# First attention: choice of guards, copy of the lone row and normalising of a chunk's output stand later in VectorE's order

**Trace summary.** The page is one execution under the profiler, slowest core; times in us unless marked ns, Lnnn a source line. Parts: engine busy times, 40 slices in busy tenths (PEclk is TensorE's granted clock), DMA queues, the critical chain, the costliest instruction groups (busy, mean ns, idle before and its releaser), DMA issues. The chain is left out here.

```text
span 1814.1 us, 36640 instructions; the slowest of 8 cores (1799.7 to 1814.1 us)
## 1 busy us (share of the span) xinstructions
PE 1630.1 (90%) x13628; PEld 1032.0 (57%) x13628; DVE 1369.5 (75%) x2574; ACT 1128.9 (62%) x1937; POOL 1264.1 (70%) x1045
## 2 busy tenths in 40 slices
PE   5799999998996899999999999999997799999982
PEld 5688888887443444444444444444554366666651
DVE  4889999985678877777777777777205788888865
ACT  3354555563785577788888888888884444444441
POOL 0699999994341177788888888888992366666660
PEclk9899999997898999999999999999998799999995
DMA  8756666602121014232323232322002300000000
GB/s 255 247 163 177 184 184 185 180 12 70 47 94 42 13 48 128 83 105 84 103 86 102 87 101 89 99 91 74 1 1 54 90 1 1 1 1 1 1 1 11
DMA packets 49785, 149.67 MB, mean 82 GB/s; under 512 B 9877, under 2 KB 14037, under 8 KB 49350
## 3 DMA queue, kind: packets, MB, share of 16 engines
q1 hardware_dynamic: 48934, 145.72, 26.1%
q0 software_dynamic: 672, 1.61, 0.4%
HBM read 141.86 MB, written 0.26 MB: 78 GB/s over the span
## 5 line engine op out<-in xcount | busy, mean ns | idle before, releaser
L1125 POOL TENSOR_TENSOR ga_probs_lo<-ga_probs,ga_probs_hi 128x512 f16<-128x512 f32 x512 | 628.9, 1237 | 158.2 <-ACT ga_probs_hi L1276 143.8
L1144 DVE CUSTOM_DVE_ANT_0 ga_junk<-ga_pm,ga_nm 128x1024 bf16<-128x1024 f32 x256 | 311.7, 1218 | 119.9 <-PE ga_pm L1321 116.4
L405 POOL TENSOR_TENSOR gat_logits<-gat_logits,gat_nm 128x512 f32<-128x512 f32 x256 | 342.1, 1375 | 73.5 <-DVE gat_logits L443 73.5
L1276 ACT ACTIVATE ga_probs_hi<-ga_probs 128x512 f16<-128x512 f32 x512 | 322.5, 630 | 47.9 <-ACT ga_probs L1272 1.1
L1272 ACT ACTIVATE ga_probs<-ga_pt 128x512 f32<-128x512 f32 x512 | 299.6, 585 | 84.1 <-PE ga_pt L1368 81.5
L1670 POOL TENSOR_TENSOR sa_probs_lo<-sa_probs 128x1024 f16<-128x1024 f32 (+2 forms) x192 | 216.5, 1141 | 124.8 <-ACT sa_probs L1796 124.4
L523 PE MATMUL gat_po<-gat_V,gat_probs 128*128 128x129 f32 x2048 | 280.4, 286 | 13.3 <-ACT gat_probs L491 13.3
L491 ACT ACTIVATE gat_probs<-gat_logits,gat_f2s 128x512 f32<-128x512 f32 x256 | 184.7, 722 | 168.1 <-POOL gat_logits L405 161.2
L1796 ACT ACTIVATE sa_probs<-sa_pt 128x1024 f32<-128x1024 f32 (+15 forms) x256 | 159.6, 624 | 177.9 <-PE sa_pt L1741 176.4
L523 PEld LDWEIGHTS gat_po<-gat_V,gat_probs 128*128 128x128 f32 x2048 | 246.7, 193 | 34.3 <-ACT gat_probs L491 23.3
L1368 PEld LDWEIGHTS ga_pt<-identb,ga_nm 128*128 128x128 bf16 x2048 | 158.6, 97 | 123.4 <-issue 1.6
(11 more groups left out here) (362 smaller groups left out, 2806.5 us busy)
## 6 DMA issues: line engine op xcount, KB each, us to landing
gat_adj<-in_adjT SPq DMA_DIRECT2D x128, 512.0 KB, 4.2
ga_adj<-in_adj SPq DMA_DIRECT2D x128, 512.0 KB, 3.5
in2T<-in_inlayer2T SPq DMA_DIRECT2D x2, 1024.0 KB, 11.9
sa_KS<-sa_khi SPq DMA_DIRECT2D x16, 128.0 KB
sa_QS<-sa_qhi POOLq DMA_DIRECT2D x8, 128.0 KB, 3.8
sa_KS<-sa_klo SPq DMA_DIRECT2D x8, 128.0 KB
sa_causA<-in_causal_rows SPq DMA_DIRECT2D x1, 512.0 KB
sa_QS<-sa_qlo POOLq DMA_DIRECT2D x4, 128.0 KB, 4.2
```

Of the source, the lines that this page charges most:

```text
L405: pool.tensor_tensor(L[:, u % LS], L[:, u % LS], NM[:, c % 2, j], ALU.add).then_inc(masked, 1)
L1125: pool.tensor_tensor(Pl[:, n % HSL], Pr[:, n % PSL], Ph[:, n % HSL], ALU.subtract).then_inc(lows, 1)
L1144: dve.tensor_tensor_reduce(junk[:], pm[:, i % 2], NM[c % 2][:, q // 4, keys], 1.0, -2 * BIG, ALU.add, ALU.max, mx[:, c % 2, h, q // 4, q % ...
L1276: nc.scalar.activation(Ph[:, n % HSL], Pr[:, n % PSL], ACT.Copy).then_inc(highs, 1)
```

**Timings so far.**

| | before |
|---|---|
| time, median of 3 runs | 1812.77 us (1812.16 to 1831.24) |
| profiled execution | 1815.93 us, span 1814.1 us |
| cores of the profiled execution | 1799.7 to 1814.1 us |
| granted TensorE clock of the cores | 0.955 to 0.961 |
| first to last mask addition of the first attention | 59.9 to 419.0 us |

**Task.**

```python
def _L0_gnn_ref(inlayer, inlayer2, adj_mat, W, b, w1, b1, w2, b2):
    h = inlayer2 @ W.T + b
    f1 = h @ w1 + b1
    f2 = h @ w2 + b2
    logits = f1[:, None] + f2[None, :]
    bias_mat = NEG_BIG * (1.0 - (adj_mat > 0).astype(jnp.float32))
    coefs = jax.nn.softmax(jax.nn.leaky_relu(logits, LEAKY_SLOPE) + bias_mat, axis=-1)
    return coefs @ inlayer
...
x = x + _L0_gnn_ref(_layernorm(x, axis=-1), L0_gnn_inlayer2, adj, ...)   # x is 4096 x 128, adj 4096 x 4096
x = x + ...   # feed-forward, second attention, second feed-forward
```

**Modification.** In a chunk with a predecessor, "choose" moves from 9.5 to 6.5 units ahead of the chunk's start. VectorE's copy of the lone row moves from 2.2 units ahead of the start to 1.1 behind it. VectorE's normalising gets an entry of its own, "finish_out", 3.5 units behind TensorE's "finish", where both stood before. The statistics of the output move by two units. The places on TensorE and ScalarE stay, and no operation is added or dropped.

```diff
--- before.py
+++ after.py
@@ -354,7 +354,7 @@
     LAG = 4
     LEAD = 4
     U = NC * NT
-    STATS = 8
+    STATS = 10
     AHEAD = 5
     with ExitStack() as ctx:
         NM = g.masks
@@ -380,11 +380,11 @@
             plan = []
             for j in range(NT):
                 plan += [(j - LEAD, "logit", c, j), (j, "exp", c, j), (j + LAG, "values", c, j)]
-            plan += [(NT - 1 + LAG + 0.3, "finish", c, 0)]
+            plan += [(NT - 1 + LAG + 0.3, "finish", c, 0), (NT - 1 + LAG + 3.8, "finish_out", c, 0)]
             plan += [(NT - 1 + LAG + STATS, "stats", c, 0)]
             for q in range(QN):
                 plan += [(q * PJ - 42.5, "convert", c, q), (q * PJ - 42.5 + AHEAD + 0.5, "count", c, q)] if c >= 1 else []
-            plan += [(-9.5 if c else -11, "choose", c, 0), (-3.6 if c else -5.6, "spread", c, 0), (-3.9, "rows", c, 0), (0.2, "alone", c, 0), (-2.2, "alone_out", c, 0)]
+            plan += [(-6.5 if c else -11, "choose", c, 0), (-3.6 if c else -5.6, "spread", c, 0), (-3.9, "rows", c, 0), (0.2, "alone", c, 0), (1.1, "alone_out", c, 0)]
             return [(at_ + c * NT, *rest) for at_, *rest in plan]
 
         plan = sorted((p for c in range(NC) for p in chunk_plan(c)), key=lambda p: p[0])
@@ -469,7 +469,7 @@
                         choose(c)
                     elif what == "alone_out":
                         alone_out(c)
-                    elif what == "finish":
+                    elif what == "finish_out":
                         finish(c)
                     elif what == "stats":
                         dve.wait_ge(out_moved, (c + 1) * CT)
```

**Predicted.** GpSimd's 256 mask additions were taken to set the pace in the first attention, with VectorE nearly as full. Sum: 1812.8 + 9 (cost) - 3 (gain), about 1819 us, range 1808 to 1830 us.

**Effect.** Slower: a run takes 0.70% more time than it did.

| | before | after |
|---|---|---|
| median time | 1812.47 us | 1824.63 us |
| ratio, with 95% interval | | 1.0070 (1.0047 to 1.0093) |
| profiled execution, span | 1815.93 us, 1814.1 us | 1825.02 us, 1823.2 us |
| start of the first to start of the last mask addition, first attention | 59.9 to 419.0: 359.1 us | 58.4 to 427.2: 368.8 us |

The kernel is 12 us slower, 0.7%. The spans of the two profiled executions differ by 9.1 us, and the mask additions of the first attention alone by 9.7 us, so the loss lies there.

What follows compares the result with a forecast made beforehand.

Steps and rivals of the forecast that it cites:

- The path of the row: First attention's chunk boundaries: choice to ScalarE's row copy takes 5.2 us, against about 3.5 us of VectorE's conversions and logits between.
- Its size: VectorE's wait for the new chunk's row: about 1.7 us at each of seven boundaries, 12 us.
- What was to come back: Part of the 12 us, since conversions take 0.68 instead of 1.44 us while GpSimd is idle; 9 us counted.
- The gain of the other moves: First attention: VectorE's wait for the lone row goes, 5.6 us at most; TensorE may lag after it, so 3 us.
- GpSimd's 16.3 us of waits: GpSimd's waits for logits, 100 to 420 us, about 2.7 us at six boundaries; mere reordering can win no more.
- TensorE's longer wait: TensorE's wait for the choice grows from 2.5 to about 6.6 us; exponential and logit buffers should mostly hold it.
- The strongest way to the other side: First logit finds the row ready; only removed waits and a better filled GpSimd count: 1807 us. No chance of its own given.

**Why the prediction was right on the time, and why two of its terms were too small.**

The forecast was 1819 us in a range of 1808 to 1830 us, as 9 us of cost less 3 us of gain. The kernel took 1824.63 us, 12 us or 0.7% more than before. The main cause of that is the later choice of the guards: with it alone put back, and all else of the change kept, the kernel took 1802.92 us, 0.9941 of the kernel before; with it alone moved, 1842.73 us, 1.0157 of it.

**The path of the row: right in kind.** The first logit of a chunk needs a row that is made from the choice by TensorE and copied by ScalarE. The forecast was that too little of VectorE's work would stand between the choice and that logit. So it is: VectorE's wait for the row rose from 1.0 us in all to 21.6 us, one wait at each of the seven boundaries between chunks, and GpSimd, which sets the pace, waited 37.0 instead of 16.3 us for logits. With the rows made earlier in TensorE's order the wait fell to 11.0 us and the profiled execution took 1815.46 us, though TensorE waited longer for the choice, 46.7 us in all against 43.1 us.

**Its size: too small.** A wait of 1.7 us a boundary was forecast, 12 us in all, as a row that comes 5.2 us behind the choice less 3.5 us of VectorE's work in between. The wait was 3.1 us. Three things made it up. First, the 5.2 us were read at one boundary of the kernel before, and it was a quick one: over the first six the row came 4.7 to 6.7 us behind the choice, 5.6 us in the mean. Second, in the changed kernel it came after 5.9 to 6.7 us at these, 6.2 us in the mean. Third, the work in between, two conversions and two logits, took 3.1 us and not 3.5, since the second conversion took 1.21 us and not 1.44. (At the last boundary no conversion stands between, and the row came after 4.5 us.)

The second of these is TensorE's clock. Where it had waited 6.5 us for the choice, the granted clock was 0.62 over the next 6 us; one unit of products took 2.07 us, and the two groups of row products 1.92 and 1.40 us. But the clock was already low in the kernel before, where TensorE waits for the choice as well. At the boundary that the forecast read, behind 2.53 us of waiting:

```profile
194.78 2.07 PE L523 MATMUL gat_po<-gat_V,gat_probs 128*128 128x129 f32 x8
...
196.64 1.31 PE L504 MATMUL gat_pr<-ident,gat_m 128*128 128x128 f32 x8
...
197.79 1.06 PE L504 MATMUL gat_pl<-ident,gat_m 128*128 128x128 f32 x8
```

```profile
194.00:200.00 6.00, 5.62 (x49) 5.63 (x50) 6.00 (x12) 2.99 (x5) 4.95 (x4) 0.74 0.46 109
```

The number behind the five busy times is the granted clock, 0.74. The unit of products took 2.07 us there too; the row products took 1.31 and 1.06 us, as the clock rose again sooner. At five of the first six boundaries of the kernel before some of these products ran at the low pace. So the longer wait did not bring the low clock about, it made the low stretch longer. With TensorE kept busy by products that nobody uses, the row came after 3.9 us where the clock stayed at 1.00, quicker than before the change; over all boundaries the wait fell from 21.6 to 13.0 us and the kernel took 1815.53 us. The Trainium skill, "TensorE: Matmul & The Clock Gate", section "What's actually happening", says that "the default state is throttled, and activity releases the throttle"; the trace agrees, with 0.62 behind the idle stretch and 1.00 where the engine was kept busy.

**A term that was left out.** The forecast took GpSimd's loss to be VectorE's wait for the row. Comparing the whole change with the same kernel and the choice put back, VectorE's wait for the row is 21.6 - 1.0 = 20.6 us longer, but GpSimd's wait for logits is 37.0 - 12.3 = 24.7 us longer. The rest is that the choice now stands straight ahead of a conversion and not of a logit: GpSimd is idle for 2.18 us behind the choice, where it is 1.57 us with the choice put back, 0.6 us more at each of six boundaries.

**What was to come back: about right.** Of 12 us, 3 us were to come back, and 2.5 us did: the sum of the additions is 331.4 us with the late choice and 333.9 us without it. The stretch of the mask additions is 368.8 us instead of 346.9 us, 21.9 us longer, which is about 24.7 us of waiting less 2.5 us. The cost was 22 us and not 9 because the waiting was twice what was forecast.

**The gain of the other moves: right in sign, too small, and for another reason.** 3 us were forecast, for VectorE's wait for the lone row (5.6 us), and it was said that reordering could win no more than GpSimd's 16.3 us of waits. With the choice put back they win 11 us. The wait for the lone row did go, but GpSimd's waits fell only from 16.3 to 12.3 us. The rest lies in the additions themselves: their sum fell from 342.1 to 333.9 us. So the reasoning left out that the order also sets how long an addition takes. In the kernel before, behind the copy of the lone row GpSimd's queue is empty, and a conversion starts 0.5 us after the next addition:

```profile
204.05 0.68 DVE L451 COPY gat_erow<-gat_pl 1x512 f32<-1x512 f32 x1 [0.43 <-PE gat_pl L512]
...
205.98 0.67 DVE L603 TENSOR_SCALAR gat_nm<-gat_adj 128x1024 bf16<-128x1024 int32 x1
...
207.89 0.67 DVE L603 TENSOR_SCALAR gat_nm<-gat_adj 128x1024 bf16<-128x1024 int32 x1
```

```profile
205.47 2.20 POOL L405 TENSOR_TENSOR gat_logits<-gat_logits,gat_nm 128x512 f32<-128x512 f32 x1 [0.84 <-DVE gat_logits L443]
```

```profile
207.63 1.96 POOL L405 TENSOR_TENSOR gat_logits<-gat_logits,gat_nm 128x512 f32<-128x512 f32 x1
```

The lines are VectorE's copy of the lone row, two conversions (L603) behind it, and the two additions that ran beside these, of the kernel before. The conversions take 0.67 us and the additions 2.20 and 1.96 us. In the steady stretch the additions take 1.16 and 1.60 us in turn and the conversion 1.44 us. With the copy of the lone row alone moved no addition took over 1614 ns, the sum of the additions was 331.6 us, and the kernel took 1805.44 us (0.9958), although GpSimd still waited 17.0 us for logits. With the normalising alone moved GpSimd's waits fell to 12.3 us, but the additions over 1.7 us grew from 18 to 30 in number and the sum of all additions to 346.9 us, and the time stayed at 1812.94 us (1.0004). So the place of the copy is the cause of the gain. How it brings the long additions about is argued from the timeline and not shown; its wait for TensorE is not needed for it, since in the first chunk the copy (at 62.69 us) waited for nothing and six long additions followed all the same. The Trainium skill, "GPSIMD Engine Reference", section "Specifications", lists GpSimd's interfaces to SBUF as shared with VectorE, with contention for some of VectorE's instructions; that additions and conversions stretch each other is compatible with it, though no run here shows that the interfaces are the reason. Why the conversion runs at its full pace in one place and the addition loses the less in another is not settled by these runs.

**The sum.** The cost was put at 9 us and was 22 us, the gain at 3 us and was 11 us. The errors point in opposite directions, and it is luck that the total missed by only 6 us. That TensorE's longer wait would mostly be held by the buffers was right: ScalarE waited 10.5 us for TensorE's products after the change and 6.8 us before. The strongest way to the other side, a row that comes before VectorE needs it, did not happen at any boundary.

**What to carry to other kernels.**

Before a small operation is moved later in an engine's order, follow its result over the other engines to its next use in the same order, and count the work that is left in between; here two conversions and two logits (3.1 us) faced a path of 6.2 us. Read that path at every occurrence and not at one, as it varied from 4.7 to 6.7 us in the kernel before. Look as well at what comes straight behind the moved operation: a conversion in place of a logit left the pacing engine idle 0.6 us longer. Moving a copy well behind its producer won more than its wait, as the additions behind it became shorter. Moves that share one change should be priced and tried apart: here one costs 22 us and the rest gain 11 us. They also depend on each other: with the rest left out, the same one costs 29 us.

**What the runs showed of the hardware that was not expected.**

- An idle time of 2.5 us of TensorE, in a stage where it is 92% busy, is followed by a granted clock of 0.74 over 6 us, and one of 6.5 us by 0.62 over 6 us. Behind either a unit of products took 2.07 us, where it takes 1.14 us at the full clock; a group of row products took up to 1.92 instead of 1.06 us. Products that nobody uses, done in that idle time, made the changed kernel about 9 us faster.
- A mask addition of 128x512 f32 on GpSimd took mostly 1.16 or 1.60 us and in some places up to 2.20 us, by where VectorE's conversion fell beside it; the conversion took 0.67 us beside the addition of 2.20 us and 1.44 us beside that of 1.60 us.
